# A sparse feed-forward stage whose expert numbers move into registers early, with high and low weights side by side

## The chip, the cores and the metric

The kernel runs on one core of a Trainium2 chip. Its time is the device time in microseconds (us) of one execution; the number compared is the median of several. Five engines work side by side, each with a queue of its own and in the order of that queue: PE (matrix products, with PEld its loads of weights), DVE (vector), ACT (scalar functions), POOL, and SP, which only starts transfers. They wait for each other through semaphores. An engine's queue also holds register instructions and loads of a word from memory into a register; these produce addresses that are known only when the kernel runs.

## The reference

The input is 8 x 512 rows of 256 numbers. A mixture of 32 experts is added to it, then an attention-like recurrence with weights that learn as they go, then the same mixture again. Only the mixture matters here:

```python
logits = x @ gate_weight.T
probs = softmax(logits)
top_vals, top_idx = top_k(probs, 8)
# of the 8, the first ones up to a summed share of 0.8 are kept
combine = sum(one_hot(top_idx, 32) * rw[..., None], axis=1)

def body(acc, params):            # for each of the 32 experts
    w_gu, w_d, ce = params        # 192 x 256, 256 x 96, one weight a row
    gu = x @ w_gu.T
    g, u = split(gu, 2, axis=-1)  # 96 and 96
    h = silu(g) * u
    return acc + h @ w_d.T * ce[:, None], None
```

A row uses few of the 32 experts. The kernel keeps the accuracy of float32 with bf16 products: it cuts each factor into a high part (the rounded value) and a low part (what is left), and adds high x high, low x high and high x low.

## The kernel before, in words

`mixed_ffn` runs twice, as ffn1 and ffn2. Its 8 blocks of 512 rows are of two kinds. Five *dense* blocks send every row through all experts, whose 32 x 96 inner features are laid out as 24 tiles of 128; in each of a block's 24 steps PE does 12 products of 512 columns for gate and up (`experts_in`, `up`, L806) and 12 products of 256 columns for down (`experts_out`, L847). Three *sparse* blocks, 1536 rows, send a row only to the experts that it needs: POOL scatters each row into slots that are grouped by expert (128 tiles of 128 slots in `xs`), and after the third dense block comes the **slot stage**, which takes two tiles at a time, 64 pairs. Then two more dense blocks follow, during which POOL fetches the slots' results (`ys`) and DVE adds them up.

What expert a tile of slots belongs to is found on the chip (`rank`, `bases`, `table`, `route_table`, during the second dense block) and kept in two small tables of words: `names` holds four expert numbers of 5 bits a word, `place` the column at which the two tiles' weights begin. One pair of the slot stage goes like this, before the change:

- SP loads the pair's rows turned (`load_pair`, L440), up to four pairs ahead; it waits for PE to be done with the pair four back.
- PE (`find`, L856 and L857) loads a word of `place`, and for every second pair one of `names`; register instructions make two column numbers of it. `pair_in` (L873) then does for each of the two tiles 6 products of 192 columns: for each half of the 256 inputs, high x high, low x high and high x low. Their right-hand side is read from the dense blocks' weights with runs of 32 columns, which all lie at a place that a register gives. They add up in PSUM banks `u`.
- ACT takes Silu of the gate half (`gates`, L707), DVE multiplies by the up half (`hidden`, L1188), ACT rounds to the high part (`hidden_high`, L714), DVE makes the low part (`hidden_low`, L1193).
- Two pairs later PE turns the parts (`turn_hidden`, L884) and DVE copies them out of PSUM (`hidden_turned`, L1200).
- Three pairs later PE does 6 products of 256 columns for down (`pair_out`, L899), with further register instructions for the place of the expert's down weights; DVE copies the result (`pair_out`, L1206), and SP stores it (`store_pair`, L446).

All orders are written out by hand: each engine's `sparse` loop lists the steps of one turn with a lag in pairs (`LAG_TURN` 2, `LAG_OUT` 3). Register instructions are those the compiler makes of `pe.snap` and of a place given by `bass.ds`: a plain register step is an ALU instruction, and the last ones before a product are fused into one.

The weights are loaded and cut into high and low parts once, in the first dense block of ffn1 (`cut_high` on ACT, `cut_low` on DVE and POOL); the down weights for the slot stage are cut in both passes (`down_high`, `down_low`).

Of the kernel before, what the change touches and what calls it, by code (L numbers as in the profile page):

```python
# [12 lines left out]
P = 128  # L13
D = 256
# [29 lines left out]
GU_STEP = SPAN * W_TILE  # L44
PLACES = 512
# [119 lines left out]
def mixed_ffn(nc, t, new_sem, tag, pick_dram, consts_dram, down_dram, src, dst, xs, ys, zeroed, w_dram=None):  # L165
# [5 lines left out]
    with ExitStack() as ctx:  # L171
# [9 lines left out]
        class s:  # L181
            arena = sb("arena", [P, 16 * W_ROW], BF16)
            xrow = arena[:, 0:RT * W_ROW].rearrange("p (t n) -> p t n", t=RT)
            d_hi = sb("d_hi", [INTER, DOWN_COLS], BF16)
            d_lo = sb("d_lo", [INTER, DOWN_COLS], BF16)
# [4 lines left out]
            place = sb("r_place", [1, PAIRS], mybir.dt.int32)  # L190
# [39 lines left out]
        consts = sb("consts", [P, P + STILES + 2], BF16)  # L230
# [20 lines left out]
        found = r_probs[0:1, :, :].rearrange("p t n -> p (t n)")[:, 0:2 * STILES]  # L251
# [5 lines left out]
        s_sg = temps[:, 0:4 * INTER].rearrange("p (j t n) -> p j t n", j=2, t=2)  # L257
        s_h = temps[:, 4 * INTER:10 * INTER].rearrange("p (j t n) -> p j t n", j=H_RING, t=2)
        s_hi = temps[:, 10 * INTER:13 * INTER].bitcast(BF16).rearrange("p (j t n) -> p j t n", j=H_RING, t=2)
        s_lo = temps[:, 13 * INTER:16 * INTER].bitcast(BF16).rearrange("p (j t n) -> p j t n", j=H_RING, t=2)  # L260
        s_y = temps[:, 16 * INTER:16 * INTER + Y_RING * 2 * D].rearrange("p (r t d) -> p r t d", r=Y_RING, t=2)
# [7 lines left out]
        g_ps = [pb(f"g{n}", [P, BLK], F32) for n in range(2)]  # L269
        u_ps = [pb(f"u{n}", [P, BLK], F32) for n in range(2)]  # L270
# [10 lines left out]
        s_gu_ps = [u_ps[n][:, :].rearrange("p (t n) -> p t n", t=2)[:, :, 0:2 * INTER] for n in range(2)]  # L281
# [56 lines left out]
        s_gu_done = sem("s_gu_done")  # L338
        s_silu_done = sem("s_silu_done")
# [13 lines left out]
        def w(part, f, a, kk):  # L353
            at = f * W_TILE + (a * KK + kk) * P
            return part[:, at:at + P]
# [7 lines left out]
        LAG_GU, LAG_TURN, LAG_OUT = 0, 2, 3  # L363
# [157 lines left out]
        def _(pool):  # L521
# [22 lines left out]
            def cut_low(c):  # L544
                cols = slice(c * STAGE, (c + 1) * STAGE)
                pool.wait_ge(w_hi_done, c + 1)
                nc.gpsimd.tensor_tensor(t.w_lo[:, cols], stage[:, c % 2, :], t.w_hi[:, cols], ALU.subtract)\
                    .then_inc(w_cut_pool, 1)

            def down_low(c):  # L550
                at = slice(c * DOWN_STAGE, (c + 1) * DOWN_STAGE)
                pool.wait_ge(d_hi_done, c + 1)
                nc.gpsimd.tensor_tensor(s.d_lo[:, at], d_stage[:, c % 2, :], s.d_hi[:, at], ALU.subtract)\
                    .then_inc(d_cut, 1)
# [66 lines left out]
        def _(act):  # L621
# [37 lines left out]
            def cut_high(c):  # L659
                if first:  # L660
                    act.wait_ge(w_in[c % 2], 16 * (c // 2 + 1))
                    nc.scalar.activation(t.w_hi[:, c * STAGE:(c + 1) * STAGE], stage[:, c % 2, :],
                                         ACT.Copy).then_inc(w_hi_done, 1)

            def down_high(c):
                act.wait_ge(d_in[c % 2], 16 * (c // 2 + 1))
                nc.scalar.activation(s.d_hi[:, c * DOWN_STAGE:(c + 1) * DOWN_STAGE], d_stage[:, c % 2, :],
# [35 lines left out]
            def gates(n):  # L703
                act.wait_ge(s_gu_done, n + 1)
                if n >= 2:
                    act.wait_ge(s_h_done, n - 1)
                nc.scalar.activation(s_sg[:, n % 2, :, :], s_gu_ps[n % 2][:, :, 0:INTER], ACT.Silu)\  # L707
                    .then_inc(s_silu_done, 1)

            def hidden_high(n):  # L710
                act.wait_ge(s_h_done, n + 1)
                if n >= H_RING:
                    act.wait_ge(s_h_turned, n - H_RING + 1)
                nc.scalar.activation(s_hi[:, n % H_RING, :, :], s_h[:, n % H_RING, :, :], ACT.Copy)\  # L714
                    .then_inc(s_hi_done, 1)

# [6 lines left out]
            for i in range(NB):  # L723
                dense(i)
                if i == HALF - 1:
                    for n in range(PAIRS + 1):
                        if n >= 1:
                            hidden_high(n - 1)
                        if 0 <= n - LAG_GU < PAIRS:
                            gates(n - LAG_GU)  # L730

        @block.tensor
        def _(pe):
# [61 lines left out]
            def table():  # L795
                pe.wait_ge(rank_read, 1)
                for n in range(2):
# [1601 lines left out]
```

## Time and profile before

| | |
|---|---|
| median of 3 runs | 2429.65 us (2427.64 to 2430.38) |
| the profiled execution | 2426.75 us |
| its span in the trace | 2425.0 us |
| granted PE clock, mean over the span | 0.959 of full speed |
| PE matmul busy | 2066.4 us (85%), 16082 matmuls |
| PE weight loads | 1362.3 us (56%) |
| DVE, ACT, POOL busy | 1616.0, 1081.2, 799.2 us |
| L873, products of gate and up in the slot stage | 1536 matmuls, 177.4 us busy, 84.1 us idle before them |

The span runs from the first to the last instruction of the program. "Idle before" is the time that an engine stood still ahead of an instruction; what follows an arrow is what ended it, and "issue" means that the engine waited for nothing the profile shows. Register instructions and loads of a word into a register are not counted as busy. In the numbered rows further down, `x56` is a count.

### The profile page before, as it was taken

The numbers are of one execution on the slowest core, as the hardware profiler recorded it, in microseconds if no ns is written. First come the engines' busy times: TensorE is split into PE (matmuls) and PEld (weight loads), VectorE is DVE, ScalarE is ACT, GpSimd is POOL, SyncE is SP. The second block draws the span as 40 slices with busy tenths as digits, with TensorE's granted clock in tenths as the row PEclk, the third lists the DMA queues.
The fourth block names the chain that finished last, engine by engine and source line by source line (L and its number), as shares of the span: only waits on it lengthen the run. The fifth ranks groups of instructions, "written<-read, shape, count | busy, mean of one in ns | idle before, by whom it ended". The sixth has DMA issues, their size and how long they took to land. (4 is left out here: it accounts for less than half of the span.)

```text
span 2425.0 us, 46300 instructions
## 1 busy us (share of the span) xinstructions
PE 2066.4 (85%) x16082; PEld 1362.3 (56%) x16082; DVE 1616.0 (67%) x3675; ACT 1081.2 (45%) x1976; POOL 799.2 (33%) x645
## 2 busy tenths in 40 slices
PE   6979997779997884788989989745999997778999
PEld 3646664445654552577767767534555565445655
DVE  6766674445885674588888888733667674445886
ACT  3523232222322574588888888621342332222322
POOL 3535740002760442223233232221134760002661
PEclk9989999999998997799999999977999999999999
DMA  3560117773221245311111110051110117674120
GB/s 122 193 237 30 55 40 157 166 160 99 59 62 53 105 156 209 99 52 39 41 50 39 45 46 23 12 178 59 40 54 26 55 34 141 164 164 125 51 66 24
DMA packets 249560, 213.91 MB, mean 88 GB/s; under 512 B 154253, under 2 KB 213207, under 8 KB 249393
## 3 DMA queue, kind: packets, MB, share of 16 engines
q1 hardware_dynamic: 230960, 190.60, 27.1%
q0 software_dynamic: 18432, 21.07, 3.1%
q8 instruction: 106, 1.74, 0.3%
q14 instruction: 62, 0.50, 0.1%
HBM read 93.99 MB, written 113.34 MB: 85 GB/s over the span
## 5 line engine op out<-in xcount | busy, mean ns | idle before, releaser
L566 POOL DMA_INDIRECT ffn_arena<-ys,ffn_r_idx x192 | 205.9, 1073 | 549.8 <-DMA ys<-ffn_slot_temps 458.9
L650 ACT ACTIVATE ffn_sg<-ffn_g 128x512 f32<-128x512 f32 x240 | 143.1, 597 | 546.9 <-PE ffn_g L806 546.8
L1832 ACT ACTIVATE scan_arena<-scan_ps 128x512 bf16<-128x512 f32 (+4 forms) x640 | 329.4, 579 | 78.1 <-PE scan_ps L1903 50.5
L847 PE MATMUL ffn_out<-w_cut,ffn_h_hi 128*128 128x256 bf16 x1920 | 331.3, 275 | 23.2 <-DVE ffn_h_lo L1146 22.6
L806 PE MATMUL ffn_g<-ffn_x_hi,w_cut 128*128 128x512 bf16 x960 | 330.1, 385 | 5.5 <-ACT ffn_sg L650 3.1
L806 PE MATMUL ffn_u<-ffn_x_hi,w_cut 128*128 128x512 bf16 x960 | 327.2, 382 | 0.0
L1131 DVE TENSOR_TENSOR ffn_su<-ffn_sg,ffn_u 128x512 f32<-128x512 f32 x240 | 164.6, 686 | 223.3 <-PE ffn_u L806 206.6
L847 PE MATMUL ffn_out<-w_cut,ffn_h_lo 128*128 128x256 bf16 x960 | 263.6, 275 | 0.0
L1903 PE MATMUL scan_ps<-scan_arena 128*128 128x128 bf16 x2688 | 238.8, 220 | 13.5 <-ACT scan_arena L1832 9.5
L873 PE MATMUL ffn_u<-w_cut,ffn_arena 128*128 x1536 | 177.4, 251 | 84.1 <-issue 80.8
L847 PEld LDWEIGHTS ffn_out<-w_cut,ffn_h_hi 128*128 128x128 bf16 x1920 | 187.1, 98 | 99.6 <-DVE ffn_h_lo L1146 18.9
L558 POOL DMA_INDIRECT xs<-ffn_arena,ffn_r_idx x192 | 199.8, 1041 | 125.5 <-DVE ffn_r_idx L1111 68.6
L1903 PEld LDWEIGHTS scan_ps<-scan_arena 128*128 128x128 bf16 x2688 | 181.3, 98 | 70.4 <-ACT scan_arena L1832 24.3
L873 PEld LDWEIGHTS ffn_u<-w_cut,ffn_arena 128*128 128x128 bf16 x1536 | 109.4, 98 | 162.0 <-issue 145.3
L1146 DVE TENSOR_TENSOR ffn_h_lo<-ffn_h,ffn_h_hi 128x512 bf16<-128x512 f32 x240 | 179.2, 747 | 14.5 <-ACT ffn_h_hi L656 13.2
L1188 DVE TENSOR_TENSOR ffn_slot_temps<-ffn_slot_temps,ffn_u 128x192 f32<-128x192 f32 x128 | 45.3, 354 | 215.1 <-ACT ffn_slot_temps L707 215.1
L806 PE MATMUL ffn_g<-ffn_x_lo,w_cut 128*128 128x512 bf16 x480 | 184.9, 385 | 0.0
L806 PE MATMUL ffn_u<-ffn_x_lo,w_cut 128*128 128x512 bf16 x480 | 183.0, 381 | 0.0
L656 ACT ACTIVATE ffn_h_hi<-ffn_h 128x512 bf16<-128x512 f32 x240 | 149.5, 623 | 67.3 <-DVE ffn_h L1140 67.3
L1140 DVE TENSOR_TENSOR ffn_h<-ffn_su,ffn_c 128x512 f32<-128x512 f32 x240 | 163.0, 679 | 14.7 <-PE ffn_c L831 14.7
L707 ACT ACTIVATE ffn_slot_temps<-ffn_u 128x192 f32<-128x192 f32 x128 | 42.4, 331 | 273.3 <-PE ffn_u L873 273.3
L806 PEld LDWEIGHTS ffn_u<-ffn_x_hi,w_cut 128*128 128x128 bf16 x960 | 94.7, 99 | 115.8 <-issue 4.5
(258 smaller groups left out, 3859.3 us busy)
## 6 DMA issues: line engine op xcount, KB each, us to landing
ys<-ffn_slot_temps SPq DMA_DIRECT2D x128, 256.0 KB, 2.6
xs<-ffn_arena SPq DMA_DIRECT2D x32, 512.0 KB, 9.1
cols<-qkv_cols SPq DMA_DIRECT2D x8, 1536.0 KB, 5.3
ffn_slot_temps<-ffn_w_dram SPq DMA_DIRECT2D x12, 768.0 KB, 4.9
rows<-qkv_rows SPq DMA_DIRECT2D x8, 1036.0 KB, 8.2
scan_rows<-rows SPq DMA_DIRECT2D x32, 259.0 KB, 2.9
scan_cols<-cols SPq DMA_DIRECT2D x32, 256.0 KB, 2.7
ffn_slot_temps<-down_s_dram SPq DMA_DIRECT2D x16, 384.0 KB, 4.5
```

The costliest lines, as they stand in the source:

```text
L558: pool.indirect_dma_start(xs, bass.IndirectOffsetOnAxis(ap=s.idx[:, k, j:j + 1], axis=0), s.xrow[:, k, :], None, bounds_check=SLOTS - 1, o ...
L566: pool.indirect_dma_start(back[:, k % 2, j, :], None, ys, bass.IndirectOffsetOnAxis(ap=s.idx[:, k, j:j + 1], axis=0), bounds_check=SLOTS - ...
L650: nc.scalar.activation(sg[:, f % 2, :], g_ps[f % 2][:, :], ACT.Silu)\
L656: nc.scalar.activation(h_hi[:, f % 3, :], h[:, f % 2, :], ACT.Copy)\
L806: ins = nc.tensor.matmul(out[:, :], w(wp, f, a, kk), xp[:, b.j, kk, :], start=(kk == 0 and n == 0), stop=(kk == KK - 1 and n == 2))
L847: ins = nc.tensor.matmul(out_ps[tt // 2][:, tt % 2, :], hp, wp[:, cols], start=(f == 0 and n == 0 and tt % 2 == 0), stop=(f == FT - 1 and ...
L873: ins = nc.tensor.matmul(s_gu_ps[n % 2][:, tt, :], xp, wp, start=(kk == 0 and m == 0), stop=(kk == KK - 1 and m == 2))
L1131: V.tensor_tensor(su[:, f % 2, :], sg[:, f % 2, :], u_ps[f % 2][:, :], ALU.mult)\
L1140: V.tensor_tensor(h[:, f % 2, :], su[:, f % 2, :], c_ps[:, :], ALU.mult)\
L1146: V.tensor_tensor(h_lo[:, f % 3, :], h[:, f % 2, :], h_hi[:, f % 3, :], ALU.subtract)\
L1832: return nc.scalar.activation(out, in_, ACT.Copy, scale=scale)
L1903: return nc.tensor.matmul(out, lhsT, rhs, start=start, stop=stop, skip_group_check=check)
```

## The change

The slot stage and what it reads are rearranged:

- **Expert numbers.** The table `place` goes, with one matmul and one DVE step of making it. The 32 words of `names` are loaded into 32 registers in the third dense block, two behind each of its steps 4 to 19 (`load_words`). In the slot stage `experts_of` shifts and masks two expert numbers out of a register, and further register instructions make the weights' place of each.
- **Weights side by side.** High and low weights, which lay in two halves of `w_cut`, now alternate in pieces of 256 columns, and the down weights of the slot stage likewise in `d_cut`. The host gives the weights in another order to match. So `pair_in` has for each half of the inputs one product of 384 columns (high rows times high and low weights) and one of 192 (low rows times high weights): 4 a tile instead of 6. High x low lands in columns of its own.
- **The extra sum.** ACT copies those columns out of PSUM (`gate_and_up`, L716), DVE adds the others (`gate_and_up`, L1207), and Silu (L722) and the product (L1214) work on that sum. PE's wait before the next use of the PSUM banks is now for the sum (`s_gu_summed`). The banks of a pair are two of four (`gu_ps`), where before it was one of two.
- **Moves.** Copying the turned parts (`hidden_turned`) goes from DVE to ACT (L735). DVE's copy of the down result stands a turn later. A turn of ACT is Silu of the pair before, copy of this pair, high part of the pair before, copy of the turned parts of two before; a turn of DVE is the result of four before, product of the pair before, sum of this pair, low part of the pair before.

On PE, a pair of ffn1's slot stage before the change, from the first load of a word to the register work for its second tile:

```order
L856 TENSOR_LOAD ffn_r_names
L857 TENSOR_LOAD ffn_r_place
L873 REGISTER_ALU x2
L873 ISA
L873 MATMUL ffn_u<-w_cut,ffn_arena 128x192 x2
L873 ISA
L873 MATMUL ffn_u<-w_cut,ffn_arena 128x192
L873 ISA
L873 MATMUL ffn_u<-w_cut,ffn_arena 128x192 x2
L873 ISA
L873 MATMUL ffn_u<-w_cut,ffn_arena 128x192
L873 REGISTER_ALU x2
```

The same stretch now (ISA is a fused register instruction, `ffn_arena` holds the turned rows):

```order
L896 REGISTER_ALU x4
L896 ISA
L896 MATMUL ffn_gu<-w_cut,ffn_arena 128x384
L898 MATMUL ffn_gu<-w_cut,ffn_arena 128x192
L896 ISA
L896 MATMUL ffn_gu<-w_cut,ffn_arena 128x384
L898 MATMUL ffn_gu<-w_cut,ffn_arena 128x192
L896 REGISTER_ALU x5
```

The loads are gone, a tile has 4 products and 2 fused instructions where it had 6 and 4, and 4 or 5 register instructions stand ahead of it instead of 2.

On PE, the down products of one tile and what stands ahead of the next one's, before:

```order
L899 REGISTER_ALU x2
L899 ISA
L899 MATMUL ffn_out<-ffn_d_hi,ffn_arena 128x256 x2
L899 REGISTER_ALU
L899 MATMUL ffn_out<-ffn_d_lo,ffn_arena 128x256
L899 REGISTER_ALU x2
```

And now:

```order
L921 ISA
L921 MATMUL ffn_out<-ffn_d_cut,ffn_arena 128x256 x2
L921 ISA
L921 MATMUL ffn_out<-ffn_d_cut,ffn_arena 128x256
L921 ISA
```

Three register instructions ahead of a tile and one within it became one and one.

On PE in the third dense block, behind the down products of its step 4, before:

```order
L847 MATMUL ffn_out<-w_cut,ffn_h_hi 128x256 x2
L847 MATMUL ffn_out<-w_cut,ffn_h_lo 128x256
L806 MATMUL ffn_g<-ffn_x_hi,w_cut 128x512
L806 MATMUL ffn_g<-ffn_x_lo,w_cut 128x512
L806 MATMUL ffn_g<-ffn_x_hi,w_cut 128x512 x2
```

And now:

```order
L866 MATMUL ffn_out<-w_cut,ffn_h_hi 128x256 x2
L866 MATMUL ffn_out<-w_cut,ffn_h_lo 128x256
L879 TENSOR_LOAD ffn_r_names x2
L828 MATMUL ffn_gu<-ffn_x_hi,w_cut 128x512
L828 MATMUL ffn_gu<-ffn_x_lo,w_cut 128x512
```

Two loads of a word stand between the down products of one step and the gate products of the next, in 16 steps.

The core of the diff:

```diff
@@ tables
-            place = sb("r_place", [1, PAIRS], mybir.dt.int32)
...
@@ ACT, slot stage
-            def gates(n):
+            def gate_and_up(n):
                 act.wait_ge(s_gu_done, n + 1)
                 if n >= 2:
                     act.wait_ge(s_h_done, n - 1)
-                nc.scalar.activation(s_sg[:, n % 2, :, :], s_gu_ps[n % 2][:, :, 0:INTER], ACT.Silu)\
-                    .then_inc(s_silu_done, 1)
+                nc.scalar.activation(s_gu[:, n % 2, :, :], s_gu_ps[n % 2][:, :, 1, :], ACT.Copy)\
+                    .then_inc(s_gu_copied, 1)
+
+            def gates(n):
+                act.wait_ge(s_gu_summed, n + 1)
+                g = s_gu[:, n % 2, :, 0:INTER]
+                nc.scalar.activation(g, g, ACT.Silu).then_inc(s_silu_done, 1)
...
+            def hidden_turned(n):
+                act.wait_ge(s_h_turned, n + 1)
+                if n >= H_RING:
+                    act.wait_ge(s_out_done, n - H_RING + 1)
+                nc.scalar.activation(s_hT[:, n % H_RING, :], s_hT_ps[n % 2], ACT.Copy).then_inc(s_hT_done, 1)
...
@@ PE, dense block and slot stage
-            def find(n, names):
-
-                if n % 2 == 0:
-                    names[n // 2] = pe.value_load(s.names[0:1, n // 2:n // 2 + 1])
-                word = pe.value_load(s.place[0:1, n:n + 1])
-                return [pe.snap((word << 5) & ((PLACES - 1) * SHARE)),
-                        pe.snap((word >> 4) & ((PLACES - 1) * SHARE))]
+            words = []
+
+            def load_words(f):
+                if f == NAMES_AT:
+                    pe.wait_ge(tab_read, 1)
+                for n in range(2 * (f - NAMES_AT), 2 * (f - NAMES_AT) + 2):
+                    if 0 <= n < STILES // 4:
+                        words.append(pe.value_load(s.names[0:1, n:n + 1]))
+
+            def experts_of(n):
+                word, at = words[n // 2], n % 2 * 10
+                return [pe.snap((word >> (at + 5 * tt) if at + tt else word) & (EXPERTS - 1)) for tt in range(2)]
...
                 if n >= 2:
-                    pe.wait_ge(s_h_done, n - 1)
...
+                    pe.wait_ge(s_gu_summed, n - 1)
+                for tt, e in enumerate(experts):
+                    out = gu_ps[:, n % 2 * 2 + tt, 0:2 * GU]
+                    at = pe.snap((e & 28) * (W_GROUP // 4) + (e & 3) * SHARE)
                     for kk in range(KK):
...
+                        nc.tensor.matmul(out, hi, both, start=(kk == 0), stop=(kk == KK - 1),
+                                         skip_group_check=True)
+                        ins = nc.tensor.matmul(out[:, 0:GU], lo, both[:, 0:2], start=False, stop=(kk == KK - 1),
+                                               skip_group_check=True)
...
-            def pair_out(n, word):
+            def pair_out(n, experts):
...
+                for tt, e in enumerate(experts):
+                    d = s.d_cut[:, bass.ds(e * (2 * D), 2 * D)]
...
+                    if i == HALF - 1:
+                        load_words(f)
...
@@ DVE, slot stage
+            def gate_and_up(n):
+                dve.wait_ge(s_gu_copied, n + 1)
+                both = s_gu[:, n % 2, :, :]
+                V.tensor_tensor(both, s_gu_ps[n % 2][:, :, 0, :], both, ALU.add).then_inc(s_gu_summed, 1)
...
-                for n in range(PAIRS + LAG_OUT):
-                    if 0 <= n - LAG_GU < PAIRS:
-                        hidden(n - LAG_GU)
+                for n in range(PAIRS + LAG_OUT + 1):
+                    if n >= LAG_OUT + 1:
+                        pair_out(n - LAG_OUT - 1)
+                    if 0 <= n - 1 < PAIRS:
+                        hidden(n - 1)
+                    if n < PAIRS:
+                        gate_and_up(n)
                     if 0 <= n - 1 < PAIRS:
                         hidden_low(n - 1)
-                    if 0 <= n - LAG_TURN < PAIRS:
-                        hidden_turned(n - LAG_TURN)
-                    if 0 <= n - LAG_OUT < PAIRS:
-                        pair_out(n - LAG_OUT)
...
@@ weights
+        self.pieces = self.w_cut[:, 0:2 * W_COLS].rearrange("p (q v n) -> p q v n", v=2, n=D)
```

## Rows read from the trace of the kernel before

**Rows 1.** Windows, both slot stages and a dense stretch: busy us by engine.

```profile
core 0: us, PE busy (x) PEld busy (x) DVE busy (x) ACT busy (x) POOL busy (x), PEclk, DMA share, GB/s
367.00:575.00 208.00, 165.55 (x1414) 100.04 (x1415) 100.52 (x256) 44.41 (x128) 0.00 (x0) 0.99 0.70 160
2015.00:2222.00 207.00, 164.58 (x1410) 99.77 (x1411) 100.01 (x256) 44.41 (x128) 0.00 (x0) 0.99 0.71 161
290.00:350.00 60.00, 60.00 (x377) 36.94 (x375) 46.11 (x97) 20.45 (x36) 38.54 (x36) 1.00 0.09 30
```

**Rows 2.** Waits from 380 to 560 us: in total, times, longest.

```profile
ACT ffn_slot_temps L707 <- PE ffn_u L873: 118.8, 56, 2.6
...
PEld ffn_u L873 <- issue: 61.7, 112, 1.3
```

**Rows 3.** Waits of SP's queue, whole span, same columns.

```profile
SPq L440 <- PE ffn_u L873: 141.6, 115, 2.4
```

**Rows 4.** Timeline of PE: start us, duration, instructions merged, idle before.

```profile
367.72 3.90 PE L873 MATMUL ffn_u<-w_cut,ffn_arena 128*128 x24 [3.51 <-issue]
...
377.01 1.36 PE L873 MATMUL ffn_u<-w_cut,ffn_arena 128*128 x12 [0.80 <-issue]
...
432.37 0.67 PE L873 MATMUL ffn_u<-w_cut,ffn_arena 128*128 x6 [0.15 <-issue]
...
567.71 1.39 PE L873 MATMUL ffn_u<-w_cut,ffn_arena 128*128 x12 [0.45 <-issue]
...
573.87 0.38 PE L806 MATMUL ffn_g<-ffn_x_hi,w_cut 128*128 128x512 bf16 x1
```

**Rows 5.** PE's register instructions and loads, 380 to 560 us: count, ns least/median/most.

```profile
L873 PEldq FUSED_REGOPS  x446: 37/46/51, 380.0 to 559.2; - x149
L873 PEldq ALU_OP  x222: 36/36/36, 380.3 to 558.7; - x111
...
L899 PEldq ALU_OP  x334: 36/36/36, 381.2 to 560.0; - x167
...
L899 PEldq FUSED_REGOPS  x111: 42/42/42, 381.4 to 559.7; - x111
...
L856 PEldq TENSOR_LOAD <-ffn_r_names x28: 297/302/541, 382.1 to 556.8; - x28
...
L857 PEldq TENSOR_LOAD <-ffn_r_place x55: 296/302/310, 382.5 to 557.4; - x55
```

**Rows 6.** Timeline of PE's weight loads, three tiles: start, duration, idle before.

```profile
431.53 0.48 PEld L873 LDWEIGHTS ffn_u<-w_cut,ffn_arena 128*128 128x128 bf16 x6 [0.67 <-issue]
...
435.01 0.52 PEld L873 LDWEIGHTS ffn_u<-w_cut,ffn_arena 128*128 128x128 bf16 x6 [1.03 <-issue]
435.75 0.47 PEld L873 LDWEIGHTS ffn_u<-w_cut,ffn_arena 128*128 128x128 bf16 x6 [0.22 <-issue]
```

**Rows 7.** Groups by line, 380 to 560 us: busy us, mean ns, idle before.

```profile
L1206 DVE COPY ffn_slot_temps<-ffn_out 128x512 f32<-128x512 f32 x56 | 38.2, 682 | 0.0
...
L714 ACT ACTIVATE ffn_slot_temps<-ffn_slot_temps 128x192 bf16<-128x192 f32 x55 | 19.9, 363 | 23.1 <-DVE ffn_slot_temps L1188 23.1
L1188 DVE TENSOR_TENSOR ffn_slot_temps<-ffn_slot_temps,ffn_u 128x192 f32<-128x192 f32 x56 | 19.8, 354 | 93.4 <-ACT ffn_slot_temps L707 93.4
...
L707 ACT ACTIVATE ffn_slot_temps<-ffn_u 128x192 f32<-128x192 f32 x56 | 18.5, 331 | 118.8 <-PE ffn_u L873 118.8
```

**Rows 8.** The page's groups by line, two dense forms of 512 elements.

```profile
L650 ACT ACTIVATE ffn_sg<-ffn_g 128x512 f32<-128x512 f32 x240 | 143.1, 597 | 546.9 <-PE ffn_g L806 546.8
...
L1131 DVE TENSOR_TENSOR ffn_su<-ffn_sg,ffn_u 128x512 f32<-128x512 f32 x240 | 164.6, 686 | 223.3 <-PE ffn_u L806 206.6
```

**Rows 9.** SP's issues of the slot stage, by line: ns least/median/most.

```profile
L440 SPq DMA_TRANSPOSE ffn_arena<-xs x128: 1226/1234/2545, 349.8 to 2203.6; - x128
...
L446 SPq DMA_DIRECT2D ys<-ffn_slot_temps x128: 359/575/1547, 379.7 to 2222.5; - x128
```

**Rows 10.** Third dense block, 274 to 365 us: a semaphore instruction, the matmuls behind.

```profile
L746 PEldq EVENT_SEMAPHORE  x1: 51/51/51, 299.8 to 299.8; - x1
...
L750 PE MATMUL ffn_misc<-ident,ffn_xn x8: 272/272/273, 302.4 to 310.9; 128*128 128x128 f32 x8
```

More of the change, by code:

```diff
@@ L267, in mixed_ffn @@
         back = s.arena[:, :].bitcast(F32).rearrange("p (r j d) -> p r j d", r=2, j=TOPK)
[L269 to L270 removed]
+        gu_ps = pb("gu", [P, 4, BLK], F32)
+        g_ps, u_ps = ([gu_ps[:, 2 * a + n, :] for n in range(2)] for a in range(2))
         c_ps = pb("c", [P, BLK], F32)
@@ L351, in mixed_ffn, with w, cut_of @@
         acc_stored = [sem(f"acc_stored{r}") for r in range(ACC_RING)]
-        def w(part, f, a, kk):
-            at = f * W_TILE + (a * KK + kk) * P
-            return part[:, at:at + P]
+        def w(v, f, a, kk):
+            return t.pieces[:, f * PIECES + kk, v, a * P:(a + 1) * P]
+        def cut_of(c):
+            of = slice(c * 2 * PIECES, (c + 1) * 2 * PIECES)
+            return (stage[:, c % 2, :].rearrange("p (q n) -> p q n", n=D), t.pieces[:, of, 0, :],
+                    t.pieces[:, of, 1, :])
         blocks = [Block(i % 2, i, FT * i, i // 2) for i in range(NB)]
@@ L891, in pair_out @@
                     pe.wait_ge(s_y_done, n - 1)
-                for tt in range(2):
-                    k = n % 2 * 2 + tt
-                    at = pe.snap((word << 8 if k == 0 else word << 3 if k == 1 else word >> (5 * k - 8))
-                                 & (DOWN_COLS - D))
+                for tt, e in enumerate(experts):
+                    d = s.d_cut[:, bass.ds(e * (2 * D), 2 * D)]
                     hi, lo = (s_hT[:, n % H_RING, (tt * 2 + k) * P:(tt * 2 + k + 1) * P] for k in range(2))
-                    d_hi, d_lo = (v[:, bass.ds(at, D)] for v in (s.d_hi, s.d_lo))
-                    for m, (hp, wp) in enumerate(((hi, d_hi), (lo, d_hi), (hi, d_lo))):
-                        ins = nc.tensor.matmul(out_ps[n % 2][:, tt, :], hp, wp, start=(m == 0), stop=(m == 2))
+                    for m, (hp, dp) in enumerate(((hi, d[:, 0:D]), (lo, d[:, 0:D]), (hi, d[:, D:]))):
+                        ins = nc.tensor.matmul(out_ps[n % 2][:, tt, :], hp, dp, start=(m == 0), stop=(m == 2))
                 ins.then_inc(s_out_done, 1)
@@ L1115, in route_table @@
                 dve.wait_ge(tab_ready, 1)
-                own.link(V.tensor_copy(found, misc[0:1, 0:2 * STILES]))
-                place = found[:, STILES:].rearrange("p (n t) -> p n t", t=2)
-                own.done(V.scalar_tensor_tensor(s.place[:, :], place[:, :, 1], float(PLACES), place[:, :, 0],
-                                                ALU.mult, ALU.add))
-                four = found[:, 0:STILES].rearrange("p (n t) -> p n t", t=4)
+                own.link(V.tensor_copy(found, misc[0:1, 0:STILES]))
+                four = found.rearrange("p (n t) -> p n t", t=4)
                 own.link(V.scalar_tensor_tensor(words, four[:, :, 3], float(EXPERTS), four[:, :, 2],
@@ L1150, in cut_low @@
                 if first:
-                    cols = slice(c * STAGE, (c + 1) * STAGE)
                     dve.wait_ge(w_hi_done, c + 1)
-                    V.tensor_tensor(t.w_lo[:, cols], stage[:, c % 2, :], t.w_hi[:, cols], ALU.subtract)\
-                        .then_inc(w_cut, 1)
+                    whole, hi, lo = cut_of(c)
+                    V.tensor_tensor(lo, whole, hi, ALU.subtract).then_inc(w_cut, 1)
             def residual(b):
```

121 lines of the change are left out of this document (57 added, 64 removed).

## The prediction

> **What bounds the kernel now.** I read the page's busy totals first (PE 85% of the span), and then asked for the same by stage, because the change touches one stage only. The slot stage runs twice, from about 367 to 575 us and from 2015 to 2222 us, 415 of the 2425.0 us [rows 1]. In it PE is not full: its matmuls are busy for 165.55 of 208 us, while in the dense stretch from 290 to 350 they fill 60.00 of 60.00 us. Next come the waits of the stage. ACT waits for PE for 118.8 of 180 us, and PE itself waits for no engine: its idle time ends with "issue" [rows 2]. SP, which starts the loads of the next pairs, waits for PE 115 times, 141.6 us in all [rows 3]. So the stage goes at the pace at which PE's queue hands out instructions, and what fills that queue between matmuls are the register instructions and the loads of words into registers, which the page does not count as busy. Pairs 4 to 63 of the first pass start from 377.01 to 567.71 us [rows 4]: 190.70 us over 59 is 3.232 us a pair. The second pass is as long [rows 1].
>
> Where the 3.232 us go: in the 56 pairs of 380 to 560 us stand 222 + 334 ALU and 446 + 111 fused register instructions, 20 a pair, and 28 + 55 loads, 1.5 a pair [rows 5]. Price of a load of a word: ahead of a pair with two of them the weight queue idles for 1.03 us, with one for 0.67 [rows 6], so 0.36 each (0.30 its own duration, [rows 5]). Price of a register instruction: before a pair's second tile, where three of them stand alone, the idle is 0.22 us, and they begin just behind the start of a weight load of about 0.10 us [rows 6]: 0.32 us for three, 0.10 each, though 0.04 to 0.05 is each one's duration. 20 x 0.10 + 1.5 x 0.36 = 2.54 us. The other 0.69 us belong to 22 matmuls, their weight loads and the semaphore instructions. The array alone needs less: six matmuls of 192 columns take 0.67 us, the last of them 0.25, so 0.085 each or 0.44 ns a column [rows 4], and a pair's 12 x 192 + 4 x 128 + 6 x 256 = 4352 columns take 1.9 us.
>
> **The change, part by part.** *PE in the slot stage.* The loads go (-0.54 us a pair). Register instructions become 4.5 on the mean and 5 ALU with 4 fused ones for the products of gate and up, and 4 fused ones for the products of down: 17.5 instead of 20 (-0.25). They move, too: the second tile now waits for six in a row instead of three, the down products for one instead of three. Matmuls become 8 + 4 + 6 = 18 instead of 22, with the same columns, since one of 384 and one of 192 take the place of three of 192. The 0.69 us of the rest stay at most, and shrink to 18/22 of themselves (0.56) at best; I take 0.62. Sum: 1.75 + 0.62 = 2.37 us, still above the array's 1.9.
>
> The Trainium skill ("DMA: Bandwidth & Descriptors", Latency and other measured facts) gives a load of a word into a register a floor of about 600 ns. By that the loads would be worth 0.9 us a pair and more; the trace has 302 ns, and it decides.
>
> *The other engines of the stage.* DVE's four steps are now the copy of the result, 0.682, sum over 384 elements, product 0.354 and low part (the same form, 0.354) [rows 7]. No row has 384 elements: between 0.354 for 192 and 0.686 for 512 [rows 7, 8] I take 0.57. Sum 1.96. ACT: copy of 384, between 0.331 for 192 and 0.597 for 512, 0.51; Silu 0.331, high part 0.363, and the turned hidden rows, moved here from DVE, at most the 0.597 of a 128x512 copy [rows 7, 8]. Sum 1.80. SP: 1.23 + 0.58 us of issue [rows 9]. All lie below 2.37 and beside PE, as long as nothing holds them up. A pair's PSUM is free after copy and sum (0.51 + 0.57 us) instead of Silu and product, but PE comes back to it only two pairs later, and the turns follow two pairs later too, so this costs nothing; without that cover the second rival below gives the price. Behind PE's new wait for that sum stand the pair's own products, for which ACT waits. SP's store now waits for a DVE copy that runs one turn later; its next load stands behind it, but four pairs are loaded ahead.
>
> *DMA.* At a share of 0.70 over 208 us, 64 pairs use 2.28 us of all 16 engines each [rows 1]. That is near 2.37, so I allow a little: **2.40 us a pair**.
>
> *The loads in the dense block.* 32 in each pass, two behind each of 16 steps, in a stretch where PE is full [rows 1]: exposed they would cost 64 x 0.36 = 23 us. But PE's queue runs ahead there: a semaphore instruction of L746 is handed out at 299.8 us and the matmuls behind it start at 302.4 [rows 10], so two loads (0.72 us) are hidden. I take 0, and keep 0 to 23. The skill ("TensorE: Matmul & The Clock Gate", the table of specifications) gives PE a queue of 64 entries; the 2.6 us agree with a deep queue.
>
> *Weights side by side.* The cuts write pieces of 256 elements instead of whole rows, and the dense products read the same widths from new places. No row shows that write; L1188, which already reads halves that lie apart, fits the line of the others. I take 0, between -1 and +3 us. The table that goes (one matmul, one DVE step, twice) is worth under 1 us.
>
> *Start and end of a pass.* The first four pairs take 9.29 us [rows 4], with six loads; without most of their 2.2 us I take -2.0. Two loads ahead of the first pair against two or three more register instructions: -0.5. At the end the last pair's copy and sum (1.1 us) lengthen the chain into the first dense matmul, now 573.87 - 567.71 = 6.16 us [rows 4], while its register work shrinks: +0.5.
>
> **The sum.** A pass: 59 x (3.232 - 2.40) = 49.1, and 2.0 + 0.5 - 0.5 = 2.0 more, 51.1 us; both 102.2. All of it lies on PE's path, since the dense blocks before and behind are PE's too, and what POOL fetches starts when the stage ends. The profiled execution took 2426.75 us (span 2425.0 and 1.75 around it): 2324.5. The median before, 2429.65, lies 2.9 above it: **2327 us**.
>
> **Rivals.** *The transfers become the bound.* For: 2.28 us of DMA a pair, and a load of a pair that takes SP 1.23 us in most cases took 2.5 once [rows 9]. If the 16 engines cannot be kept over 0.85 busy, a pair takes 2.28/0.85 = 2.68. Against: SP waits 141.6/115 = 1.2 us a pair for PE, so it would manage 2.0. Time: 2 x (59 x 0.55 + 2.0) = 69, 2361.
>
> *The work ahead is not better covered than now.* Array and register work of before add up to 1.9 + 2.54 = 4.4 us and take 3.23, 0.73 of it. If longer runs of register instructions in front of a tile overlap no better, 0.73 x (1.9 + 1.75) = 2.66 us a pair, and if the loads in the dense block are not covered either, their 23 us show: 2 x (59 x 0.57 + 2) - 23 = 48, 2382. For: six instructions in a row before the second tile. Against: rows 10.
>
> *Slower: ACT and DVE become one chain.* A pair now passes from one to the other for copy, sum, Silu, product, high part, low part, then PE turns it and ACT copies it: 0.51 + 0.57 + 0.33 + 0.35 + 0.36 + 0.35 + 0.3 + 0.6 = 3.4 us, some 3.65 with eight handovers of 0.03 (as now between L707 and L1188). It decides if pair n's chain must end before pair n+1's copy can start: then 3.65 a pair, 2 x (59 x 0.42 - 2) = 46 us slower, 2476. For: both engines work strictly in their written order. Against: the order takes pair n's copy ahead of pair n-1's high part, so two pairs are under way at once.
>
> **How the numbers follow.** Forecast 70 in 100, transfers 15, poor cover 10, one chain 3, anything else 2. The forecast's own range comes from 2.24 us a pair (rest 0.56 and register work at 0.096) to 2.55: 2 x (59 x 0.99 + 2) = 121 and 2 x (59 x 0.68 + 2) = 84, 2309 to 2346. For 8 in 10 I stretch it over the transfers' case and part of poor cover: 2303 to 2378. A measurement of this kernel can tell about 0.2%, 5 us, from no change. Faster 0.95, same 0.01, slower 0.04.
>
> **What would show it.** Right: no load of a word in the slot stage, pair starts 2.3 to 2.5 us apart, PE's waits there still "issue", PE at 60 of 60 in the dense block with the loads, PE busier than 0.9 in the stage. Transfers: PE waits there for the load of the pair, DMA share over 0.85. Poor cover: pair starts at 2.6 to 2.7 with "issue", and new idle time of 0.3 to 0.7 us at each of the 16 steps. One chain: PE waits for the sum or the low part on DVE. I am wrong if the register instructions cost much more or less than 0.10 us each when five of them follow each other.

## The result and the profile after

The changed kernel takes 2337.35 us (median of 4 runs, 2336.32 to 2338.69) against 2428.64 (4 runs, 2427.30 to 2430.38) for the kernel before, measured beside it: a ratio of 0.9624, 95% interval 0.9607 to 0.9641. It saves 91.3 us; the forecast was 102.2 saved and 2327 us, with a range of 2303 to 2378. The profiled execution has a span of 2334.5 us, 90.5 less than before.

First the windows of the two slot stages and of the dense stretch, the counterpart of [rows 1]:

```profile
core 0: us, PE busy (x) PEld busy (x) DVE busy (x) ACT busy (x) POOL busy (x), PEclk, DMA share, GB/s
367.00:527.00 160.00, 141.83 (x1147) 87.78 (x1146) 107.42 (x255) 95.05 (x256) 0.00 (x0) 0.99 0.96 206
1970.00:2131.00 161.00, 141.62 (x1152) 87.79 (x1153) 107.99 (x255) 95.06 (x256) 0.00 (x0) 1.00 0.93 206
290.00:350.00 60.00, 60.00 (x378) 37.05 (x377) 46.13 (x95) 20.44 (x35) 38.76 (x37) 1.00 0.10 30
```

The stage went from some 206 us to some 161, twice; that is the whole gain. PE's share of it rose from 0.80 to 0.89, the DMA share from 0.70 to 0.96. The dense stretch, which now holds the loads of the words, still has PE at 60.00 of 60.00.

PE's timeline, the counterpart of [rows 4] (first pair, pairs 4 and 63, the first dense matmul behind the stage):

```profile
366.74 0.33 PE L896 MATMUL ffn_gu<-w_cut,ffn_arena 128*128 x1 [2.28 <-DVE ffn_x_in L1180]
...
375.22 0.33 PE L896 MATMUL ffn_gu<-w_cut,ffn_arena 128*128 x1 [0.36 <-issue]
...
521.23 0.33 PE L896 MATMUL ffn_gu<-w_cut,ffn_arena 128*128 x1 [0.22 <-issue]
...
527.63 0.38 PE L828 MATMUL ffn_gu<-ffn_x_hi,w_cut 128*128 128x512 bf16 x1
```

From 375.22 to 521.23 lie 59 pairs: 2.475 us each, 2.477 in the second pass. All pair times below, unless said, are the mean of both passes over these 59 pairs, 2.476 for this kernel (2.48 in the expectations, which took in the pairs before them).

The waits from 380 to 520 us, as [rows 2] (total, times, longest):

```profile
ACT ffn_slot_temps L716 <- PE ffn_gu L898: 55.9, 56, 1.2
PEld ffn_gu L896 <- issue: 49.0, 118, 0.6
```

ACT still waits for PE, and PE's weight loads still for "issue": the kind of bound has not changed. SP's queue, over the whole span, as [rows 3]:

```profile
SPq L448 <- PE ffn_gu L898: 63.2, 102, 3.1
```

It waits for PE 0.6 us each time, where it was 1.2. The register instructions of 380 to 520 us, as [rows 5], and the loads of words over the whole span (count, ns least/median/most, first and last start):

```profile
L896 PEldq ALU_OP  x537: 32/36/36, 380.1 to 519.2; - x179
...
L896 PEldq FUSED_REGOPS  x227: 46/46/108, 380.0 to 519.6; - x114
...
L921 PEldq FUSED_REGOPS  x225: 46/46/46, 381.1 to 519.9; - x113
...
L879 PEldq TENSOR_LOAD <-ffn_r_names x64: 295/300/534, 280.1 to 1945.9; - x64
```

No load stands in a slot stage. A pair has 9.5 plain and 8 fused register instructions, as counted ahead. Last the groups by line that [rows 7] had, 380 to 520 us:

```profile
L1226 DVE COPY ffn_slot_temps<-ffn_out 128x512 f32<-128x512 f32 x57 | 39.0, 684 | 0.0
L1207 DVE TENSOR_TENSOR ffn_slot_temps<-ffn_gu,ffn_slot_temps 128x384 f32<-128x384 f32 x57 | 31.8, 558 | 44.8 <-ACT ffn_slot_temps L716 44.8
...
L716 ACT ACTIVATE ffn_slot_temps<-ffn_gu 128x384 f32<-128x384 f32 x56 | 27.5, 491 | 55.9 <-PE ffn_gu L898 55.9
...
L735 ACT ACTIVATE ffn_arena<-ffn_misc 96x512 bf16<-96x512 bf16 x29 | 16.9, 582 | 0.0
```

The sum over 384 elements takes 0.558 us and the copy 0.491, between the bounds of the prediction and near the values that it took (0.57 and 0.51).

### The profile page after: what moved, and what is told of

The parts are those of the page before. It is cut to its first block and busy times, and to the rows that moved or that the text cites. A ratio compares the mean times of both kernels' runs of the same rounds, so it can differ in the third digit from the quotient of the medians.

```text
span 2334.5 us, 45078 instructions
## 1 busy us (share of the span) xinstructions
PE 2022.9 (87%) x15568; PEld 1340.4 (57%) x15568; DVE 1633.0 (70%) x3673; ACT 1182.6 (51%) x2232; POOL 797.5 (34%) x645
## 5 line engine op out<-in xcount | busy, mean ns | idle before, releaser
L828 PE MATMUL ffn_gu<-ffn_x_hi,w_cut 128*128 128x512 bf16 x1920 | 617.7, 384 | 5.6 <-ACT ffn_sg L658 3.1
L658 ACT ACTIVATE ffn_sg<-ffn_gu 128x512 f32<-128x512 f32 x240 | 143.1, 597 | 540.9 <-PE ffn_gu L828 540.8
L828 PE MATMUL ffn_gu<-ffn_x_lo,w_cut 128*128 128x512 bf16 x960 | 368.5, 384 | 0.0
L1152 DVE TENSOR_TENSOR ffn_su<-ffn_sg,ffn_gu 128x512 f32<-128x512 f32 x240 | 164.8, 687 | 223.8 <-PE ffn_gu L828 207.2
L828 PEld LDWEIGHTS ffn_gu<-ffn_x_hi,w_cut 128*128 128x128 bf16 x1920 | 191.2, 100 | 213.9 <-issue 14.6
L1923 PE MATMUL scan_ps<-scan_arena 128*128 128x128 bf16 x2688 | 238.7, 220 | 13.5 <-ACT scan_arena L1852 9.5
L1923 PEld LDWEIGHTS scan_ps<-scan_arena 128*128 128x128 bf16 x2688 | 181.3, 98 | 70.4 <-ACT scan_arena L1852 24.3
L896 PE MATMUL ffn_gu<-w_cut,ffn_arena 128*128 x512 | 150.0, 333 | 39.3 <-issue 20.7
L828 PEld LDWEIGHTS ffn_gu<-ffn_x_lo,w_cut 128*128 128x128 bf16 x960 | 94.9, 99 | 91.1 <-issue 4.2
L1207 DVE TENSOR_TENSOR ffn_slot_temps<-ffn_gu,ffn_slot_temps 128x384 f32<-128x384 f32 x128 | 71.4, 558 | 103.9 <-ACT ffn_slot_temps L716 103.9
L1923 PE MATMUL scan_ps<-scan_arena,ident_bf 128*128 128x512 bf16 x288 | 109.5, 380 | 31.2 <-ACT scan_arena L1852 28.1
L716 ACT ACTIVATE ffn_slot_temps<-ffn_gu 128x384 f32<-128x384 f32 x128 | 62.9, 491 | 134.6 <-PE ffn_gu L898 133.6
```

Of the source, the lines that this page charges most:

```text
L658: nc.scalar.activation(sg[:, f % 2, :], g_ps[f % 2][:, :], ACT.Silu)\
L828: ins = nc.tensor.matmul(out[:, :], w(v, f, a, kk), xp[:, b.j, kk, :], start=(kk == 0 and n == 0), stop=(kk == KK - 1 and n == 2))
L896: nc.tensor.matmul(out, hi, both, start=(kk == 0), stop=(kk == KK - 1), skip_group_check=True)
L1152: V.tensor_tensor(su[:, f % 2, :], sg[:, f % 2, :], u_ps[f % 2][:, :], ALU.mult)\
L1923: return nc.tensor.matmul(out, lhsT, rhs, start=start, stop=stop, skip_group_check=check)
```

## The experiments

**What sets the 2.476 us: PE's queue or the transfers?** The profile alone leaves this open. The waits say "issue", but at 0.96 busy the DMA engines look like a bound, by one of the two signs that the prediction had given (a share over 0.85; the other, a wait of PE for the pair's load, is not among the waits of 380 to 520 us). Four runs separate the two.

*All places constant.*

```
- word, at = words[n // 2], n % 2 * 10
- return [pe.snap((word >> ... ) & (EXPERTS - 1)) for tt in range(2)]
+ return [(2 * n + tt) % EXPERTS for tt in range(2)]
- at = pe.snap((e & 28) * (W_GROUP // 4) + (e & 3) * SHARE)
+ at = (e & 28) * (W_GROUP // 4) + (e & 3) * SHARE
```

> The places of the experts are constants (pair n takes experts 2n and 2n+1 of 32), so the slot stage holds no register instruction at all; the words are still loaded in the dense block, and nobody reads them. The products use other experts' weights, with the same shapes and counts. Theory (PE's instruction queue sets the pace, 17.5 register instructions a pair are most of it): the pair falls from 2.48 us to what is bound next, the array at 1.9 or DVE at 2.0, so 1.9 to 2.1, and the time to 2337 - 2 x 59 x 0.4 to 0.55 = 2272 to 2295 us. Rival (the transfers set the pace; the DMA engines are busy for 0.97 of the stage): the pair stays at 2.4 to 2.48 us, 2328 to 2337.

Measured: 2319.12 us. In one point the expectation is wrong: the words that nobody reads were not loaded either. The pair falls to 2.07 us, as the queue theory has it, so the register work is what holds it at 2.476. The time is not the 2272 to 2295 us that was expected. Most pairs take 1.86 us, the array's own time; some take 2.5 to 4, and the waits (380 to 500 us) say why:

```profile
DVE ffn_slot_temps L1225 <- DMA ys<-ffn_slot_temps: 12.5, 13, 1.5
PEld ffn_gu L895 <- DMA ffn_arena<-xs: 12.2, 11, 2.2
PE ffn_gu L895 <- DMA ffn_arena<-xs: 9.3, 8, 1.9
```

Some pairs now wait for transfers, so these look like the next bound, at about 2.1; a run further down halves the loads to see. But 2.476 to 2.07 over 2 x 59 pairs is 48 us, and the time fell by 18 only. That stayed open here; it is settled below.

*Four more register instructions a pair.*

```
  for tt, e in enumerate(experts):
+     for _ in range(2):
+         e = pe.snap(e & (EXPERTS - 1))
```

> Four more register instructions a pair: each expert's number is masked with 31 twice more, two instructions ahead of each tile. Theory (PE's queue): each costs the 0.097 us that lie between two of them in the trace, 0.39 us a pair, pair 2.87 us, 2337 + 46 = 2383. Rival (transfers): they fit beside the transfers, pair within 0.1 us of 2.48, at most 2349.

Measured: 2383.75 us, 2.850 us a pair. The whole price shows: 0.374 / 4 = 0.094 us for each, though the trace gives each a duration of 0.032 to 0.036. The Trainium skill ("Perfetto Trace Analysis", Sequencer-only Instruction) says that of such an instruction the profiler shows only the execution, and not what the sequencer does around it; the 0.094 beside the 0.036 agree with that.

*Half the load.*

```
- sp.dma_start(s_xT[:, n % X_RING, :, :], xs[n * 2 * P:(n + 1) * 2 * P, :] ..., transpose=True)
+ parts = 2 * KK if n < X_RING else KK
+ sp.dma_start(s_xT[:, n % X_RING, 0:parts, :], xs[n * 2 * P:(n + 1) * 2 * P, 0:parts * P] ..., transpose=True)
```

> From the fifth pair on, a pair's load brings the high halves of its rows only (256 of 512 columns, 128 KB instead of 256); the low halves in the buffer are those of an earlier pair, the products are the same in number and shape. Theory (PE's queue): nothing changes but the DMA share, pair 2.48, time 2332 to 2340. Rival (transfers): a pair moves a quarter fewer bytes and falls by 0.4 us or more to the next bound, 2290 or less.

Measured: 2334.71 us, 2.475 us a pair. The windows of 380 to 500 us, first of the changed kernel and then of this run:

```profile
380.00:500.00 120.00, 106.78 (x871) 66.34 (x872) 82.25 (x196) 71.53 (x194) 0.00 (x0) 1.00 1.00 212
```

```profile
380.00:500.00 120.00, 106.80 (x876) 66.71 (x874) 81.45 (x194) 71.84 (x195) 0.00 (x0) 1.00 0.64 161
```

The DMA share falls from 1.00 to 0.64 and PE's busy time stays the same to 0.02 us. In the changed kernel the transfers are not the bound, at a DMA share of 1.00.

*The loads of words back in the stage.*

```
  def experts_of(n):
+     if n % 2 == 0:
+         words.append(pe.value_load(s.names[0:1, n // 2:n // 2 + 1]))
  # in the dense block the loads go, the wait ahead of them stays
```

> The words of expert numbers are loaded in the slot stage again, one ahead of every second pair, instead of in the dense block; all else as in the changed kernel. Theory (a load costs PE's queue 0.36 us in the stage and nothing in the dense block): +0.18 us a pair, pair 2.66, 2337 + 2 x 32 x 0.36 = 2360. Rival 1 (transfers bound, or the load is covered): pair 2.48, 2337. Rival 2 (the loads in the dense block had cost 0.36 each as well): 2337, with the pair at 2.66 and the dense block shorter by 11.5 us a pass.

Measured: 2369.92 us, 2.752 us a pair: 0.276 more, 0.55 for a load, not 0.36. The two stages are 33 us longer together. The dense blocks ahead of them, which no longer hold the loads, are hardly shorter: the first pair starts at 366.40 us instead of 366.74, and in the second pass 433.1 us instead of 433.4 behind the last matmul of the scan, which stands between the passes. So the loads in the dense block are hidden to within 0.3 us a pass, and having them out of the stage is worth half as much again as was priced. The loads of the first pass (ns least/median/most):

```profile
L883 PEldq TENSOR_LOAD <-ffn_r_names x31: 297/492/854, 369.0 to 532.9; - x31
```

One took 302 in the slower stage before [rows 5] and takes 300 in the dense block, so a load does not take the same time in every stage. What slows it here was not tried. The Trainium skill's floor of about 600 ns ("DMA: Bandwidth & Descriptors", Latency and other measured facts) lies above the median of all three, nearest to this one; the measured times decide.

**What the fused register instructions cost.** Two runs take four of the eight away, each time four others, with enough plain ones added to stay above 2.1 us, where the waits for transfers begin.

```
# as with four more, and in pair_out
- for tt, e in enumerate(experts):
+ for tt in range(2):
+     e = (2 * n + tt) % EXPERTS
```

> As the run with four more register instructions a pair (2.845 us a pair), but the places of the down products' weights are constants, so the four fused instructions of the down products are gone; the down products use other experts' weights. Theory (the fused instructions cost PE's queue more than the 0.10 us of the prediction, as their spacing of 0.124 in the trace says): pair 2.845 - 4 x 0.124 = 2.35. By 0.10 each: 2.445. Rival (the down products' fused instructions are handed out while the array is busy with earlier products, so they cost nothing): 2.85.

Measured: 2325.41 us, 2.351 us a pair: (2.850 - 2.351) / 4 = 0.125 us each.

```
- at = pe.snap((e & 28) * (W_GROUP // 4) + (e & 3) * SHARE)
+ at = (2 * n + tt) % EXPERTS // 4 * W_GROUP + tt * SHARE
  # in pair_out
+ for _ in range(6):
+     e = pe.snap(e & (EXPERTS - 1))
```

> The places of the gate and up weights are constants, so six plain and four fused register instructions a pair are gone; the numbers are still taken from the words, and masked six times more a tile ahead of the down products, so that 15.5 plain and 4 fused ones stand where 9.5 and 8 stood. The products of gate and up use other experts' weights. A plain one is 0.091 us (2.845 - 2.481 over four). Theory: 2.481 + 6 x 0.091 - 2 x 0.124 - 2 x 0.157 = 2.46 us a pair. With 0.10 for each fused one: 2.63. Rival (only register work ahead of the products of gate and up counts, since the queue runs ahead in the down products): below 2.2.

Measured: 2.480 us a pair, so (2.476 + 6 x 0.0935 - 2.480) / 4 = 0.139 each, if a plain one ahead of the down products costs the 0.0935 us that it costs ahead of the others. That it costs nothing there is out: the pair would be below 2.2. (Its time, 2373.98 us, carries the 30 us that the run with constant places also had.)

**The wide product alone.**

```
- nc.tensor.matmul(out, hi, both, ...)
+ for v in range(2):
+     nc.tensor.matmul(out[:, v * GU:(v + 1) * GU], hi, both[:, 2 * v:2 * v + 2], ...)
```

> The product of 384 columns is made as two of 192 (high by high, high by low), everything else as in the changed kernel: a pair has 22 matmuls instead of 18, and four more fused register instructions for the second half's place. Theory (PE's queue): four matmuls with their weight loads at 0.03 to 0.06 each and four fused ones at 0.124, +0.62 to 0.74 us a pair, 3.1 to 3.2 us, 2337 + 118 x 0.68 = 2417: most of the gain is then the wide product's. Rival (the array, same columns): 2.48, 2337, and the gain is that of the register work alone.

Measured: 2399.84 us, 2.975 us a pair, both below what was expected. (Both halves start a sum in one bank here, so the sums are not the reference's; the instructions are as said.) That is 0.50 more for the same columns: about the price of four fused instructions (0.50 to 0.56), which leaves nothing visible for four more matmuls and weight loads; the two were not tried apart. So of the 91 us some 62 hang on the wide product, and the loads and the rest are worth 29 where the products are narrow.

**A version with less register work.** If PE's queue is the bound, a layout in which a place is the number times 32 must pay. The weights are stored with the group of four experts inside the piece:

```
- self.pieces = self.w_cut[:, 0:2 * W_COLS].rearrange("p (q v n) -> p q v n", v=2, n=D)
+ self.grid = self.w_cut[:, :].rearrange("p (s q g n) -> p s q g n", s=SPAN, q=4 * PIECES, n=P)
- at = pe.snap((e & 28) * (W_GROUP // 4) + (e & 3) * SHARE)
- both = t.w_cut[:, bass.ds(at, W_GROUP)] ...
+ both = t.w_cut[:, :].rearrange("p (s q c) -> p q s c", s=SPAN, c=FT // SPAN * P)[
+     :, kk * 4:kk * 4 + 4, :, bass.ds(e * SHARE, SHARE)]
```

> A version that might beat both: the columns of the weights are stored with the group of four experts as the inner index (place of a piece's expert = its number x 32), so that a place needs no separate work on the group and the rest: six plain register instructions a pair fall away (3.5 plain and 8 fused ones stay). The weights' cuts are written by two instructions instead of one, in the first dense block only. Theory (PE's queue): 2.481 - 6 x 0.091 = 1.94 us a pair by the queue, near the array's 1.86, and the transfers then hold it at the 2.09 of the run with fixed places: 2337 - 118 x 0.35 to 0.39 = 2291 to 2296, up to 2320 if the stage between is as much longer as it was there. Rival (the register work had been hidden): 2337.

Measured: 2318.45 us (4 runs, 2314.57 to 2319.72), ratio to the kernel before 0.954, interval 0.9524 to 0.9556. The pair is at 2.09 us as expected, but the time is at the far end of the range: the scan between the passes, which nothing here touches, took 649.9 us where the changed kernel has 619.5. (From the first to the last matmul of the scan.) It took 650.0 in the run with constant places and 649.2 with fixed gate places, and 619.4 to 621.4 in the other five. Windows of 40 us in the scan:

```profile
1017.70:1057.70 40.00, 33.53 (x387) 26.54 (x387) 31.14 (x64) 30.94 (x56) 10.71 (x6) 0.96 0.14 42
1057.70:1097.70 40.00, 36.48 (x449) 28.87 (x445) 34.25 (x70) 34.44 (x62) 10.70 (x6) 1.00 0.17 53
1097.70:1137.70 40.00, 33.29 (x370) 26.19 (x368) 31.05 (x64) 29.64 (x55) 10.71 (x6) 0.91 0.11 33
```

In every turn of the scan's loop but the last PE stands idle once, for 3.8 to 4.5 us, and toward the end of that time or just behind it the granted clock falls to 0.5 (1.2 GHz) for some us. The place is the loop's branch. Timeline of PE where it ends, and PE's branch in the loop (ns least/median/most):

```profile
1039.33 0.61 PE L1928 MATMUL scan_ps<-scan_arena,ident_bf 128*128 128x512 bf16 x1 [3.84 <-issue]
```

```profile
L1764 PEldq COMPARE_BRANCH  x6: 83/4548/5002, 1034.7 to 1424.4; - x6
```

The matmul behind it takes 0.61 us where L1923, its line in the changed kernel, has 0.38. The same branch there:

```profile
L1759 PEldq COMPARE_BRANCH  x6: 76/208/222, 1054.3 to 1415.3; - x6
```

The DMA queue that brings instructions (q8 on the page) moves more, too; first the changed kernel, then this one:

```profile
q8 instruction: 100, 1.64, 0.3%
```

```profile
q8 instruction: 142, 2.33, 0.4%
```

These are packets of 16.4 KB. In each of the five disturbed turns of the loop 9 of them move; the changed kernel moves one in all the turns from 1040 to 1420 us. Two runs change nothing but the place of the loop in PE's stream:

```
  # load_words(f), first pass, 16 steps
+ for _ in range(16):
+     pe.wait_ge(tab_read, 1)
```

The 256 waits become 128 instructions in the trace.

> As the version with new places, with 128 more instructions on PE in the first pass: waits for a semaphore that has long been passed, 8 in each of 16 steps of the dense block. Between the passes, in the scan that no edit touches, the runs with fixed places, with fixed gate places and with new places all took 650 us instead of 620: PE's branch at the end of the loop lasted about 4.5 us there, PE stood idle for 3.8 us each time and the granted clock fell behind it, and the queue of instructions moved 136 to 146 packets instead of 100. Their PE programs of the first pass are, against the changed kernel, about 1150 and 384 shorter and 128 longer; those of the undisturbed runs 0, 256 and 768 longer. Theory (where the loop comes to lie in the instruction stream, in steps of 256, decides): 384 shorter and 128 longer again is 256 shorter, the scan takes 620 us, the instruction queue some 100 packets, time 2318 - 30 = 2288. Rival (the faster slot stage or the new places of the weights disturb the scan in another way): 2318.

Measured: 2289.71 us (4 runs, 2285.59 to 2290.87), ratio to the kernel before 0.9423, interval 0.9408 to 0.9439: faster than both kernels, by 139 and 48 us. The scan takes 620.3 us; the branch and the instruction queue:

```profile
L1767 PEldq COMPARE_BRANCH  x6: 76/208/227, 1031.4 to 1392.4; - x6
```

```profile
q8 instruction: 97, 1.59, 0.3%
```

> The changed kernel with the same 128 waits on PE in the dense block of the first pass, and nothing else. Theory (the place of the loop in PE's instruction stream): the scan takes 650 us instead of 620, with PE branches of over 3 us, 2337 + 30 = 2367, and the slot stage is unchanged at 2.48 us a pair. Rival (the scan is disturbed by something else in the earlier runs): 2337.

Measured: 2366.28 us, 29 more than without the 128 waits, with a slot stage of 2.473 us a pair in the first pass and a scan of 650.4 us:

```profile
L1762 PEldq COMPARE_BRANCH  x6: 82/4661/4983, 1053.7 to 1443.6; - x6
```

```profile
q8 instruction: 145, 2.38, 0.4%
```

The rival, that faster slots or new places disturb the scan, is out: the disturbance comes and goes with 128 instructions that do nothing. What these instructions change, that the loop lies elsewhere in the stream, fits the other runs as well: with 256 or 768 more instructions on PE ahead of the scan than in the changed kernel, or as many, it takes 620 us, with some 1150 fewer (constant places) or 128 more (fixed gate places) 650. The Trainium skill ("Advanced Engine Details and Errata", ISA Cache) has an instruction cache in lines of 16 KB, 256 instructions; the 16.4 KB a packet and the step of 256 in these runs agree with it. Why one place of the loop has its code loaded again in each turn and the other has not, no run here shows.

**What holds the version at 2.1 us.**

> As the padded version with new places, with loads of the high halves only from the fifth pair on (128 KB instead of 256 a pair). Theory (with the register work out of the way the transfers hold the pair at 2.1 us, the array would need 1.86): 1.87 to 1.92 us a pair, 118 x 0.2 = 24 us less than with whole loads. Rival (DVE or a chain of ACT and DVE holds it at 2.1): no change against whole loads.

(The edit is that of the half load above.) Measured: 2274.61 us, 1.99 us a pair against 2.11 for the padded version: 15 us less, not 24. With six plain register instructions gone the transfers do count, where with them they did not; but halving the load takes only half of the way to 1.86. Waits for loads and stores remain in this run (from 380 to 490 us DVE waits 7.9 us for stores and PE 4.5 us for loads; in the padded version with whole loads 12.6 and 11.0), so what holds the other half was not settled.

**Is the chain of ACT and DVE near the bound?**

```
- nc.scalar.activation(s_hT[:, n % H_RING, :], s_hT_ps[n % 2], ACT.Copy).then_inc(s_hT_done, 1)   # ACT
+ V.tensor_copy(s_hT[:, n % H_RING, :], s_hT_ps[n % 2]).then_inc(s_hT_done, 1)                    # DVE
```

> The copy of the turned hidden rows is done by DVE again, as in the kernel before (0.414 us each), instead of by ACT; all else as in the changed kernel. Theory (PE's queue): DVE is then busy for 1.96 + 0.41 = 2.37 of 2.48 us a pair, still below the pair; 2337, within 12 us. Rival (the changed kernel's pair is held by the chain through DVE and ACT): at least 0.1 us a pair more, 2349 or over.

Measured: 2340.09 us, and a pair at 2.474, where the changed kernel has 2.476. Windows of 380 to 520 us:

```profile
380.00:520.00 140.00, 124.76 (x1021) 77.63 (x1020) 114.03 (x284) 62.65 (x171) 0.00 (x0) 1.00 0.96 212
```

PE's 124.76 us of 140 are as before that edit; DVE goes to 0.81 busy and costs nothing. Here the engines beside PE have slack.

## Why the prediction came out, and where it did not

*The bound.* PE's queue sets the pace after the change: four added register instructions cost 46 us, and loading half of a pair's bytes saved nothing. That it set the pace before rests on the rows and on the gain; no run tried it on that kernel.

*The pair: 2.40 forecast, 2.476 measured; this is the step that missed.* Its counts were right, its prices were not. Term by term:

| term | forecast, us a pair | from the runs |
|---|---|---|
| 9.5 plain register instructions | 0.95 (0.10 each) | 0.89 (0.0935) |
| 8 fused ones | 0.80 (0.10) | 1.06 (0.125 and 0.139) |
| matmuls, weight loads, semaphores | 0.62 | 0.53 (what is left) |
| allowance for DMA | 0.03 | 0 |
| sum | 2.40 | 2.476 |

The mis-sized term is the fused instructions, at 1.06 instead of 0.80 us: one price of 0.10 us was read from three instructions ahead of a second tile [rows 6], two plain and one fused, and put on both kinds. By the prices of the runs those three make 0.31 to 0.33 us, close to the 0.32 that was read, but the two kinds do not cost the same. That the pair came within 0.08 us is in part luck, as the other three terms were 0.18 too high together. 0.076 x 2 x 59 pairs is 9.0 of the 11.7 us by which the span's saving, 90.5, missed 102.2. The prices are not constants either: put on the counts of before (some 10 plain, 10 fused, 1.5 loads at 0.36) they add up to 3.4 us with 0.65 for the rest, and the pair took 3.23.

*Start and end of a pass.* Forecast 2.0 us a pass in all. The first pass shows 0.8 for the first four pairs (9.29 to 8.48), 1.0 for the start of the first pair (367.72 to 366.74), and -0.2 at the end (6.16 to 6.40): 1.6. For a part of those four pairs the array is the bound: behind an idle time of 2.28 us the granted clock fell to 0.51 (1.2 GHz is half of the full 2.4), PE had no gap, and a matmul of 384 columns took 0.52 us instead of 0.33.

```profile
369.00:372.00 3.00, 3.00 (x15) 1.58 (x14) 1.68 (x5) 1.47 (x4) 0.00 (x0) 0.51 1.45 223
```

This is not the whole reason for the missing part of the 2.0 counted for the loads: in the second pass the granted clock was 1.00 over the four pairs, and they still gave 1.0 only (9.14 to 8.10). The second pass loses 0.3 at its end, and its first pair starts 433.4 us behind the last matmul of the scan, where it was 431.1. The loads are not the reason, as without them it is 433.1; the cause is open. With the 1.2 us that the dense blocks between the first stage and the scan are shorter, this accounts for the other 2.7 of the 11.7 us.

*Loads in the dense block at 0:* right within 0.3 us a pass, PE 60.00 of 60.00 there. *Their price in the stage, 0.36:* read from the rows of the kernel before, and not tried on it; 0.55 in the faster stage.

*ACT 1.80 and DVE 1.96 a pair:* measured 1.79 (0.491 + 0.361 + 0.354 + 0.582) and 1.94 (0.684 + 0.558 + 0.349 + 0.349), beside PE, as said.

*Transfers become the bound:* did not happen, but one of its two signs did, with the DMA share at 0.96. That one was badly chosen; the other, a wait of PE for the load, was the good one: it is missing here and is there in the run with constant places. The price was too high as well: with the register work gone a pair takes 2.1 us with these transfers, not 2.68. *Poor cover* (2.66) and *one chain* (3.65) did not happen; the last run of the experiments moved 0.4 us a pair onto DVE for nothing.

*Signs:* pair starts 2.3 to 2.5 apart on the mean, waits "issue", no load in the stage were met; PE at 0.89 in the stage is just under the 0.9 asked for. The sign of being wrong, a price far from 0.10 us where five register instructions follow each other, was not met (0.0935); it looked at plain ones alone, not at the fused ones that missed.

## What to carry to other kernels

Where an engine's idle time ends with "issue", count the register instructions in front of its work and price each kind by a run that adds or removes four of them, not by their durations: here a plain one costs 0.094 us and a fused one 0.125 to 0.139, and a layout in which a place is one number times a constant was worth 48 us, with the loop behind it undisturbed. A DMA share near 1 proved no bound here; look for a wait that ends with a transfer, and try it with fewer bytes. When an edit shortens a kernel by less than the stage it touches, compare the stages it does not touch: a loop can get slower because it comes to lie elsewhere in the instruction stream, and 128 idle instructions tell.

## What the runs showed that was not expected

- PE's branch at the end of the scan's loop takes 0.21 us or 4.5 us, depending on how many instructions stand ahead of it; PE stands idle for 3.8 to 4.5 us there, a stretch at a granted clock of 0.5 comes with it, and five turns cost 30 us.
- A load of a word into a register took 0.30 us in the dense block and 0.49 (median, up to 0.85) in a slot stage with a DMA share of 0.84.
- A DMA share of 1.00 fell to 0.64 with no effect on the time of a pair.
